# Two-layer recurrent block: differences of neighbouring tokens from a partition-shifted copy instead of a transpose

### What is the reference?

```python
x = L0_attn_x                                   # [8, 4096, 1024]
# layer 0
xn = layernorm(x)
k, v, r = xn @ Wk.T, xn @ Wv.T, sigmoid(xn @ Wr.T)
wkv = scan over tokens of k*v with a decay per feature
s = (r * wkv) @ Wo.T
g = silu((silu(xn @ wg.T) * (xn @ wu.T)) @ wd.T)  # hidden 3072
x = x + s * g
# layer 1
xn = layernorm(x)
diffs = xn[:, 1:] - xn[:, :-1]                  # difference of neighbouring tokens
# for every token, over the last 8 differences:
mag = norm(diffs);  normed = diffs / mag;  weight = position_weight * tanh(2 * mag)
influence = softmax(2 * cos(normed, guidance)) @ guidance    # 512 guidance rows
s = sum(weight * (0.6 * normed + 0.4 * influence)) / sum(weight)
g = silu(xn @ (ternary(W) * scale).T)
x = x + s * g
```

### What was edited?

The copy of `dif` is no longer made by transposing `eT`. SyncE issues, for each tile, a DMA that copies the first 127 rows of `xnt` one partition down into `dif`, and a second one that carries the last row to row 0 of the next tile's `dif` (through a small DRAM tensor from one chunk to the next, since `dif` has five slots). VectorE then makes `dif` by subtracting the shifted copy from `xnt`. `eT` is still made from `xn1T`. The flips of layer 1's tiles are spread over three feature blocks instead of two, a tile buffer is written again only when its shift, its row copy and its subtraction are done, and VectorE's order in `kvr` is new.

```diff
@@ def sp(e) @@
+        def shift(c, j):
+            t = 4 * c + j
+            if t >= 5:
+                e.wait_ge(q["num_mm"], t - 3)
+            if j == 0 and c > 0:
+                e.wait_ge(cr[1], 16 * 2 * c)
+                e.dma_start(out=dif[0:1, t % 5, :], in_=row_d).then_inc(q["row"], 16)
+            e.wait_ge(q["ap1_d"], t + 1)
+            e.dma_start(out=dif[1:128, t % 5, :], in_=xnt[j % 2][0:127, :]).then_inc(sh[j % 2], 16)
+            if j < 3:
+                if t >= 4:
+                    e.wait_ge(q["num_mm"], t - 2)
+                e.dma_start(out=dif[0:1, (t + 1) % 5, :], in_=xnt[j % 2][127:128, :]).then_inc(cr[j % 2], 16)
+            elif c + 1 < NCH:
+                if c > 0:
+                    e.wait_ge(q["row"], 16 * c)
+                e.dma_start(out=row_d, in_=xnt[j % 2][127:128, :]).then_inc(cr[j % 2], 16)
...
                 e.dma_start(out=ring[u % NR][:, 0:cols], in_=src).then_inc(ld[u % NR], 16)
+                if u in (3, 4):
+                    shift(c - 1, 2 * u - 6)
+                    shift(c - 1, 2 * u - 5)
...
+        for j in range(NT):
+            shift(NCH - 1, j)
@@ def pe(e) @@
-        def e_flip(c, j):
-            e.wait_ge(q["e_d"], 4 * c + j + 1)
-            if j >= 2:
-                e.wait_ge(q["dif_ev"], 4 * c + j - 1)
-            else:
-                e.wait_ge(q["x1_ev"], 4 * c + j + 3)
-            flip(j % 2, lambda b: eT[:, b, j * 128:(j + 1) * 128], "e_tp")
...
@@ def kvr(c), TensorE @@
                 f1(c - 1, 0, 0)
-                for j in range(NT):
-                    e_flip(c - 1, j)
                 f1(c - 1, 1, 2)
...
-                    if eb < 2:
-                        x1_flip(c - 1, 2 * eb)
-                        x1_flip(c - 1, 2 * eb + 1)
-                    elif eb < 4:
-                        e_flip(c - 1, 2 * eb - 4)
-                        e_flip(c - 1, 2 * eb - 3)
+                    if eb == 0:
+                        x1_flip(c - 1, 0)
+                        x1_flip(c - 1, 1)
+                    elif eb < 3:
+                        x1_flip(c - 1, eb + 1)
@@ def dve(e) @@
         def ln1_apply(c, j):
             if j >= 2:
                 e.wait_ge(q["x1_tp"], 4 * c + j - 1)
+                e.wait_ge(q["dif_d"], 4 * c + j - 1)
+                e.wait_ge(cr[j % 2], 16 * (2 * c + 1))
...
-        def dif_evict(c, j):
+        def token_diffs(c, j):
             t = 4 * c + j
-            e.wait_ge(q["e_tp"], t + 1)
-            e.tensor_copy(dif[:, t % 5, :], pt[j % 2]).then_inc(q["dif_ev"], 1)
+            e.wait_ge(sh[j % 2], 16 * (2 * c + j // 2 + 1))
+            if j > 0:
+                e.wait_ge(cr[(j - 1) % 2], 16 * (2 * c + (j - 1) // 2 + 1))
+            elif c > 0:
+                e.wait_ge(q["row"], 16 * c)
+            else:
+                e.wait_ge(q["row0_d"], 1)
+            e.tensor_tensor(dif[:, t % 5, :], xnt[j % 2][:], dif[:, t % 5, :], ALU.subtract).then_inc(q["dif_d"], 1)
@@ def kvr(c), VectorE @@
             if c == NCH:
+                token_diffs(L, 0)
                 ln1_apply(L, 2)
+                token_diffs(L, 1)
                 ln1_apply(L, 3)
+                token_diffs(L, 2)
+                token_diffs(L, 3)
                 for j in range(NT):
                     diffs(L, j)
-                for j in range(NT):
-                    dif_evict(L, j)
                 return
...
             kv(c, 0)
+            token_diffs(L, 0)
             ln1_apply(L, 2)
+            token_diffs(L, 1)
             ln1_apply(L, 3)
+            kv(c, 1)
             diffs(L, 0)
             diffs(L, 1)
-            kv(c, 1)
+            kv(c, 2)
+            token_diffs(L, 2)
+            token_diffs(L, 3)
             diffs(L, 2)
+            kv(c, 3)
             diffs(L, 3)
-            kv(c, 2)
-            dif_evict(L, 0)
-            dif_evict(L, 1)
-            kv(c, 3)
-            dif_evict(L, 2)
-            dif_evict(L, 3)
```

More of the change, by code:

```diff
@@ L80, in build_fused @@
     b_d = dram("b_d", [6, 128, 4096], BF16, "Internal")
+    row_d = dram("row", [1, D], BF16, "Internal")
     es = contextlib.ExitStack()
@@ L148, in build_fused @@
              "cl0", "cl1", "cl2", "cl3", "ld0", "ld1", "ld2", "ld3", "wb0", "wb1", "wb2", "wb3", "st0", "st1", "stg0", "stg1",
-             "x0_tp", "x1_tp", "e_tp", "k_mm", "v_mm", "r_mm", "gate_mm", "up_mm", "o_mm", "du_mm", "dn_mm",
+             "x0_tp", "x1_tp", "sh0", "sh1", "cr0", "cr1", "row", "k_mm", "v_mm", "r_mm", "gate_mm", "up_mm", "o_mm", "du_mm", "dn_mm",
              "den_mm", "dots_mm", "gw_mm", "num_mm", "f1_mm", "g_tp", "tot_mm",
@@ L153, in build_fused @@
              "dpre", "bs0_d", "bn0_d", "ap0_d", "t1_d", "x1_d", "bs1_d", "bn1_d", "ap1_d", "col_d", "kv_d",
-             "e_d", "dif_ev", "den_d", "mc_d", "rs_d", "mg_d", "gw_ev", "tg_d", "h_d", "scan_d", "wkv_d", "out_d",
+             "row0_d", "e_d", "dif_d", "den_d", "mc_d", "rs_d", "mg_d", "gw_ev", "tg_d", "h_d", "scan_d", "wkv_d", "out_d",
              "gnrm_d", "asum_d", "scl_d", "wp_d", "wl_d",
@@ L162, in build_fused @@
     st = [q["st0"], q["st1"]]
+    sh = [q["sh0"], q["sh1"]]
+    cr = [q["cr0"], q["cr1"]]
     stg = [q["stg0"], q["stg1"]]
@@ L370, in x1_flip @@
             flip(j % 2, lambda b: xnt[j % 2][:, b * 128:(b + 1) * 128], "x1_tp")
-        def e_flip(c, j):
-            e.wait_ge(q["e_d"], 4 * c + j + 1)
-            if j >= 2:
-                e.wait_ge(q["dif_ev"], 4 * c + j - 1)
-            else:
-                e.wait_ge(q["x1_ev"], 4 * c + j + 3)
-            flip(j % 2, lambda b: eT[:, b, j * 128:(j + 1) * 128], "e_tp")
         def den(c):
             e.wait_ge(q["w_a"], c + 1)
-            e.wait_ge(q["dif_ev"], 4 * c + 4)
+            e.wait_ge(q["x1_ev"], 4 * c + 4)
             o = ps[:, 5, 0:NT]
@@ L394, in dots @@
             if i == 0:
-                e.wait_ge(q["dif_ev"], 4 * c + 4)
+                e.wait_ge(q["x1_ev"], 4 * c + 4)
+                e.wait_ge(q["e_d"], 4 * c + 4)
             elif i == 1:
@@ L624, in ln0_apply @@
                 e.wait_ge(q["x1_tp"], 4 * (c - 2) + j + 3)
+                e.wait_ge(cr[j], 16 * 2 * (c - 1))
             e.wait_ge(q["r0_p"], 4 * c + j + 1)
@@ L742, in kvr @@
                     e.tensor_copy(xn1T[:, :, XO - 1:XO], xn1T[:, :, XO + T - 1:XO + T]).then_inc(q["col_d"], 1)
+                else:
+                    e.memset(dif[0:1, 0, :], 0.0).then_inc(q["row0_d"], 1)
                 for j in range(3):
@@ L893, in square @@
             t = 4 * c + j
-            e.wait_ge(q["dif_ev"], t + 1)
+            e.wait_ge(q["dif_d"], t + 1)
             if j == 0 and c > 0:
@@ L959, in kvr @@
                 if c > 0:
-                    if eb < 2:
-                        x1_evict(L, 2 * eb)
-                        x1_evict(L, 2 * eb + 1)
+                    if eb == 0:
+                        x1_evict(L, 0)
+                        x1_evict(L, 1)
+                    elif eb < 3:
+                        x1_evict(L, eb + 1)
                     elif 3 <= eb < 5:
```

### What did one profiled run look like?

One profiled execution on the slowest core, in us unless ns is written; L12 is line 12 of the kernel. 1 busy time (PEld: TensorE's weight loads), 2 busy tenths in 40 slices (PEclk: granted clock), 3 DMA queues, 4 the chain that ended last, 5 costly groups with the idle time before them and its releaser, 6 DMA issues.

```text
span 1947.0 us, 25839 instructions; the slowest of 8 cores (1927.9 to 1947.0 us)
## 1 busy us (share of the span) xinstructions
PE 1789.1 (92%) x8894; PEld 828.4 (43%) x8894; DVE 728.3 (37%) x1247; ACT 520.8 (27%) x775; POOL 258.5 (13%) x585
## 2 busy tenths in 40 slices
PE   2836688999999999999999999999999999999986
PEld 1312233544444444444444444444444444444432
DVE  2113443353433533353433433354433433354233
ACT  1213111423223322333223322332223322332123
POOL 2010021100111011100110011200110010200012
PEclk9977899999999999999999999999999999999988
DMA  8997879434433444434434444433534444433401
GB/s 223 197 223 216 193 208 237 152 130 152 157 124 136 157 138 155 151 131 145 158 114 146 152 134 154 162 131 130 177 115 147 152 130 157 148 119 122 156 14 43
DMA packets 49373, 291.36 MB, mean 150 GB/s; under 512 B 5856, under 2 KB 6240, under 8 KB 26208
## 3 DMA queue, kind: packets, MB, share of 16 engines
q1 hardware_dynamic: 42336, 251.98, 37.5%
q0 software_dynamic: 4032, 27.26, 9.1%
q10 hardware_dynamic: 2880, 10.49, 1.6%
HBM read 272.93 MB, written 44.04 MB: 163 GB/s over the span
## 4 chain that ended last, share of the span: by engine, by line
PE 81%; DMA 11%; DVE 4%; issue 2%; ACT 1%; POOL 1%; SPq 0%; DVEq 0%; POOLq 0%; ACTq 0%
PE ps L530 30%; PE ps L483 16%; PE ps L591 14%; PE ps L420 6%; PE ps L576 5%; DMA tg<-wlT 4%; DMA tg<-guid 3%; PE ps L457 3%; PE ps L401 3%; PE ps L347 2%; DMA ring<-w_d 1%; DMA onesb<-ones 1%; DVE bst L640 1%; PE ps L452 1%; PE ps L448 1%
## 5 line engine op out<-in xcount | busy, mean ns | idle before, releaser
L530 PE MATMUL ps<-xn0T,ring 128*128 128x512 bf16 x3072 | 701.3, 386 | 53.3 <-ACT sgt L993 47.6
L530 PEld LDWEIGHTS ps<-xn0T,ring 128*128 128x128 bf16 x3072 | 301.8, 99 | 423.8 <-issue 81.0
L483 PE MATMUL ps<-xn0T,ring 128*128 128x512 bf16 x1536 | 339.8, 381 | 4.5 <-DMA ring<-b_kvr 3.2
L591 PE MATMUL ps<-ring,h 128*128 128x512 bf16 x1536 | 336.7, 379 | 2.9 <-DMA ring<-w_d 2.6
L793 DVE TENSOR_TENSOR h<-ps,sgt 128x512 bf16<-128x512 f32 x192 | 132.5, 690 | 535.4 <-PE ps L530 357.9
L993 ACT ACTIVATE sgt<-ps 128x512 bf16<-128x512 f32 x192 | 114.4, 596 | 467.3 <-PE ps L530 431.5
L483 PEld LDWEIGHTS ps<-xn0T,ring 128*128 128x128 bf16 x1536 | 149.4, 98 | 181.4 <-issue 8.5
L591 PEld LDWEIGHTS ps<-ring,h 128*128 128x128 bf16 x1536 | 149.0, 98 | 180.0 <-issue 4.3
L576 PE MATMUL ps<-ring,trs 128*128 128x512 bf16 x512 | 114.8, 383 | 3.0 <-DMA ring<-w_o 3.0
L420 PE MATMUL ps<-wl_tern,xn1T 128*128 128x512 bf16 x512 | 117.3, 383 | 0.0
L635 DVE TENSOR_TENSOR t<-kvs,g 128x512 bf16<-128x512 bf16 x64 | 26.8, 419 | 227.8 <-ACT g L931 227.8
(11 more groups left out here) (119 smaller groups left out, 1296.3 us busy)
## 6 DMA issues: line engine op xcount, KB each, us to landing
ring<-b_gu SPq DMA_DIRECT2D x84, 1024.0 KB, 4.9
ring<-b_kvr SPq DMA_DIRECT2D x56, 768.0 KB, 4.7
ring<-b_d SPq DMA_DIRECT2D x42, 1024.0 KB, 5.5
out<-tg SPq DMA_DIRECT2D x32, 512.0 KB, 6.7
ring<-b_o SPq DMA_DIRECT2D x14, 1024.0 KB, 5.5
ring<-w_gu POOLq DMA_DIRECT2D x12, 1024.0 KB, 14.5
b_gu<-ring SPq DMA_DIRECT2D x12, 1024.0 KB, 12.4
xa<-x SPq DMA_DIRECT2D x16, 512.0 KB, 7.5
```

The costliest lines, as they stand in the source:

```text
L483: m = e.matmul(ps[:, KVR_BANKS[n % 6], :], wv[:, k, i, :], xn0T[:, i, :], start=(i == 0), stop=(i == DB - 1))
L530: m = e.matmul(ps[:, (2 * hb + k) % 4, :], wv[:, hb % 2, k, i, :], xn0T[:, i, :], start=(i == 0), stop=(i == DB - 1))
L591: m = e.matmul(ps[:, j, :], h_sb[:, 8 * v + b, j * 128:(j + 1) * 128], wv[:, b, :], start=(v == 0 and b == 0), stop=(v == 2 and b == 7))
```

### What were the times without the change?

| | |
|---|---|
| time, median of 3 | 1954.14 us (1952.81 to 1955.71) |
| profiled execution | 1948.72 us, span of its slowest core 1947.0 us (cores 1927.9 to 1947.0) |
| TensorE (PE) busy | 1789.1 us, 92% |
| VectorE (DVE) / ScalarE (ACT) / GpSimd (POOL) busy | 37% / 27% / 13% |
| chain that ended last, by engine | PE 81%, DMA 11%, DVE 4%, issue 2%, ACT 1%, POOL 1% |
| mean granted TensorE clock | 0.977 of full speed on the slowest core |
| DMA | 291.36 MB, mean 150 GB/s |

### What was expected?

TensorE was taken to bound the kernel where the change acts; 12.6 us at the boundaries plus 6 us at the end gave 18.6 us, so 1954.1 becomes about 1936 us, range 1931 to 1943.

### What happened to the run time?

New time over old: 1.0971, so slower.

The changed kernel takes 2144.01 us against 1954.08 us of the kernel before, run beside it: a ratio of 1.0971 (95% interval 1.0949 to 1.0992), 190 us slower. The forecast was 1936 us. Some executions of a kernel show the cores of one die, or of both, at a lower granted clock and take longer; such runs (one of four of the changed kernel, two of five of the one with the shift cut at 112 rows) are left out of every ratio, and without them the medians given here fall by about 1 us at most.

What follows compares the result with a forecast made beforehand.

Steps and rivals of the forecast that it cites:

- A 768 KB load lands in 4.7 us, so a 254 KB shift lands in 3 to 5 us: Shifting DMAs, at boundaries and the kernel's end: each shift's landing estimated at 3 to 5 us from a weight load's landing.
- The next weight loads have similar slack: At a boundary: weight loads, like VectorE's key-block product, have more than 10 us of slack, so shift landings should stall nothing.
- The strongest way to the other side: Landings of 12.4 us: VectorE's products 3 us late per boundary, 9 us added at the end, about 1970 us; slower 0.05.
- TensorE's share of the gain, 12.6 us: At the seven inner boundaries: two pairs of difference transposes removed at each, 0.90 us per pair, 12.6 us saved.
- The end of the kernel, the window denominators 6 us earlier: After the last chunk: shifts replace flips waiting behind the first gate product, so denominators come near 1896.5 instead of 1902.49.

### Why was the prediction wrong?

**The main cause.** Each shift copies 127 rows, and such a copy ran on one of the 16 DMA engines (DMA share 0.07, 25 GB/s), where it takes 10.2 us. With the shift cut into 112 and 15 rows, and nothing else changed, the kernel took 1933.9 us instead of 2144.0; cut into 113 and 14 rows it took 2108.2. The cost came in two places. At each of the seven boundaries the next chunk's projections took 22.8 to 25.1 us longer, 167.6 us in all: TensorE waited for weights, whose loads SyncE issues in order behind the shifts (11.94 us at the last boundary), and for normalised tiles, whose buffers are written again only after a shift and its subtraction (8.34 us there). At the end VectorE subtracted one tile every 10.2 us, 25.7 us in all.

**"A 768 KB load lands in 4.7 us, so a 254 KB shift lands in 3 to 5 us": wrong, and the step that failed.** The estimate went by bytes and took for granted that any copy uses the engines as a 128-row weight load does. A shift took 10.2 us on its one engine, 127 rows of 2 KB at 80 ns each, and four of them stood in line for it: at the last boundary and at the end VectorE could subtract only 13.2 to 20.5 us after a shift's issue. Whether rows or bytes set the 80 ns can't be told, since every row here is 2 KB. For 112 rows the estimate would have been on the safe side: that copy landed in 2.5 us.

**"The next weight loads have similar slack": wrong.** The prediction gave the loads behind the shifts more than 10 us of slack, as if issuing a shift cost SyncE nothing. The DMA issued behind a shift held the queue for 4.3 to 10.5 us, four times at the last boundary, and the loads of the sixth to eighth key blocks went out together at 1843.30 there, after TensorE had run out of weights at 1842.7; the first product that needed them started 11.3 us later. In a kernel before to which only four such copies per boundary were added, with no engine waiting for them, the projections at a boundary grew from 46.2 to 69.5 us and the kernel took 2117.25 us instead of 1952.19.

**The strongest way to the other side, "landings of 12.4 us, for about 1970 us": right direction, far too small.** It priced VectorE's products being late, 3 us per boundary, and neither the weight loads behind the shifts nor the tile buffers that the shifts keep. At the end it had 9 us, where 25.7 were measured. It was also given too small a chance: the range of 12 us rested on a landing that no row of the profile showed for a copy of this shape.

**TensorE's share of the gain, 12.6 us: right.** The transposes of two tiles' differences do cost 0.9 us, and the change removes two such pairs per boundary. In the run with 112 and 15 rows, which has all of the change but the one-engine copy, the last boundary's projections took 44.46 us against 46.23, 1.77 us less, and the seven boundaries together 12.5 us less.

**The end of the kernel, the window denominators 6 us earlier: right in kind, given a fast shift.** With 112 and 15 rows the way from the first normalised tile to the denominators shortened from 25.28 to 20.36 us, 4.9 us. As the changed kernel stands it grew to 50.95.

**The clock.** TensorE's granted clock over the last boundary's projection stage was 0.88, between its levels of 1.2 and 2.4 GHz, where it had been 1.00. It fell after TensorE's waits: 0.73 from 1821.0 to 1831.7, just behind the wait of 6.26 us, and 1.00 from 1831.7 to 1843.0. Of the 23.3 us it makes up some 5 us (an estimate: TensorE was busy for 48.2 us in the stage instead of 45.1, though the 1.8 us of transposed differences were gone). With the shift cut into 112 and 15 rows, where those waits are gone, the mean clock over the cores was back at 0.973 to 0.979. So it belongs to the loss and is not another cause of it.

### What carries over to other kernels?

Count the rows of a DMA before its bytes: a prime number of rows just under 128 ran on one engine, and cutting off 15 rows, so that 112 remain, turned 10 per cent slower into 1 per cent faster. Of larger copies only 112, 113 and 127 rows were tried, so these runs don't show whether the divisors of the number decide or, say, that 112 is a multiple of 16. A landing time read from a profile holds for copies of that shape only (here 4.7 us for 768 KB in 128 rows, 10.2 us for 254 KB in 127). Where one queue issues both a copy and the loads that feed the bottleneck, ask how long the copy holds the queue, not only who waits for its data.

### What did the runs show that was not expected?

A shift's own issue took 0.6 us, and the time showed up on the instruction behind it: 9 us on a 2 KB row copy in the changed kernel, 7.7 us on the 14-row copy in the cut at 113, 10.04 us on a weight load in the kernel before with idle copies. The line that holds the queue in the profile is thus not the one that is slow. The first copy behind a shift at the last boundary was held only 4.30 us, and at the end of the kernel 0.62 us, so something of a shift can be queued ahead; how much was not measured.
